# Two-layer autoencoder on one core: logits from fp32 matmuls on four 32-row groups, padded inputs, 8 KB rows

### What is the reference?

```python
# x: (512, 10202) float32, w: (10202, 32) float32, b: (32,) float32
h = sigmoid(x @ w + b)        # (512, 32)
y = sigmoid(h @ w.T)          # (512, 10202)
```

### What was edited?

Logits come from fp32 operands. The vocabulary is padded to 10,240 and dealt on the host in strips of 2,048 columns; each strip has four banks of 512, and bank g of a strip takes partitions 32g to 32g+31 of the transposed w (`wT_sb`) and of h (`h_sb`), in which h stands four times (`join` now has four column groups). Each 512 columns of logits are one fp32 matmul of 32 rows, in a row group of its own. 20 fp32 transposes of 128 columns and three copies on VectorE replace the splits, the 80 bf16 transposes and the ScalarE copies; they finish before the first sum begins. `partial_ps` and `total_ps` now lie in the logits' first buffer, and there are four logits buffers of two banks instead of two. w and bias arrive in one load of 128 rows, x in ten equal 1 MB loads for each half; small loads and the tail load are gone. Loops are written out. Issue order is as before: w, loads of both halves, then stores.

```diff
 import concourse.bass as bass
 from concourse import mybir
 P = 128
+D = 32
 GROUPS = 4
-D = 32
-PARTS = 3
 BATCH, VOCAB = 512, 10202
 HALVES = 2
 HB = BATCH // HALVES
-TILES = -(-VOCAB // P)
-FULL = TILES - 1
...
+BTILES = HB // P
 BANK = 512
+STRIP = GROUPS * BANK
+STRIPS = -(-VOCAB // STRIP)
+BLOCKS = STRIPS * (BANK // P)
+TILES = BLOCKS * GROUPS
+CHUNKS = 10
+CHUNK = TILES // CHUNKS
 PAIR = 2
-PAIR_BUFFERS = 2
-ROUND = 2 * PAIR * BANK
...
+PAIRS = GROUPS // PAIR
+PAIR_BUFFERS = 4
+HALF_PAIRS = BTILES * STRIPS * PAIRS
+PIECES = [(s, s + 1) for s in range(STRIPS)]
+assert CHUNK % GROUPS == 0 and HALF_PAIRS % PAIR_BUFFERS == 0
 F32 = mybir.dt.float32
-BF16 = mybir.dt.bfloat16
 ALU = mybir.AluOpType
 ACT = mybir.ActivationFunctionType
-def autoencoder(nc, x_main, x_tail, w_main, w_tail, bias, y):
+def autoencoder(nc, x, wb, y):
     with ExitStack() as ctx:
         def sb(name, shape, dt=F32):
             return ctx.enter_context(nc.sbuf_tensor(name, shape, dt))
@@ -68,221 +40,150 @@
         def sem(name):
             return ctx.enter_context(nc.semaphore(name))
-        x_sb = sb("x_sb", [P, CHUNKS, CHUNK * HB])
-        y_sb = sb("y_sb", [P, SLOTS, ROUND])
...
+        x_sb = sb("x_sb", [P, TILES * HB])
+        y_sb = sb("y_sb", [P, BTILES, STRIPS * STRIP])
+        wb_sb = sb("wb_sb", [P, TILES * D + 1])
+        wT_sb = sb("wT_sb", [P, BLOCKS * P])
         partial_sb = sb("partial_sb", [P, HB])
-        h_sb = sb("h_sb", [PARTS * D, HB])
-        h_rest = sb("h_rest", [PARTS * D, HB])
...
+        h_sb = sb("h_sb", [P, HB])
+        ident = sb("ident", [P, P])
+        join = sb("join", [P, P])
         warm = sb("warm", [P, 1])
-        join = sb("join", [P, PARTS * D])
         logits_ps = psum("logits_ps", [P, PAIR_BUFFERS, PAIR, BANK])
-        turned_ps = psum("turned_ps", [P, TURN_BUFFERS, BANK])
-        partial_ps = psum("partial_ps", [P, BANK])
-        total_ps = psum("total_ps", [P, BANK])
+        partial_ps = logits_ps[:, 0, 0, 0:HB]
+        total_ps = logits_ps[:, 0, 1, 0:HB]
         w_loaded = sem("w_loaded")
-        w_tail_loaded = sem("w_tail_loaded")
-        w_tail_cleared = sem("w_tail_cleared")
-        bias_loaded = sem("bias_loaded")
         x_loaded = [sem(f"x_loaded{c}") for c in range(CHUNKS)]
         masks_cleared = sem("masks_cleared")
         masks_step = sem("masks_step")
-        w_split = sem("w_split")
-        w_parts_free = sem("w_parts_free")
-        turned_free = sem("turned_free")
-        x_free = sem("x_free")
+        w_turned = sem("w_turned")
+        wT_ready = sem("wT_ready")
+        x_used = sem("x_used")
         partial_copied = sem("partial_copied")
         total_ready = sem("total_ready")
         h_ready = sem("h_ready")
-        h_split = sem("h_split")
         logits_ready = sem("logits_ready")
         logits_free = sem("logits_free")
-        y_stored = [sem(f"y_stored{q}") for q in range(ROUNDS)]
+        y_stored = [[sem(f"y_stored{b}{s}") for s in range(len(PIECES))] for b in range(BTILES)]
         MASK_STEPS = 1 + GROUPS
-        X_DMAS = [1] * (CHUNKS - 1) + [2]
-        def turned(buf):
-            return turned_ps[0:PARTS * D, buf, :].bitcast(BF16)
+        TURNS = [(0, 2), (2, 4), (4, 5)]
         block = ctx.enter_context(nc.Block())
         @block.sync
         def _(sp):
-            sp.dma_start(w_sb[:, 0:FULL * D], w_main[:, :]).then_inc(w_loaded, 16)
-            sp.sem_inc(x_free, CHUNKS)
-            with sp.Fori(0, HALVES) as half:
+            sp.dma_start(wb_sb[:, :], wb[:, :]).then_inc(w_loaded, 16)
+            for half in range(HALVES):
                 for c in range(CHUNKS):
-                    sp.wait_ge(x_free, half * CHUNKS + (c + 1))
-                    first, last = c * CHUNK, min((c + 1) * CHUNK, FULL)
...
+                    if half > 0:
+                        sp.wait_ge(x_used, (half - 1) * CHUNKS + c + 1)
+                    sp.dma_start(x_sb[:, c * CHUNK * HB:(c + 1) * CHUNK * HB],
+                                 x[half, :, c * CHUNK * HB:(c + 1) * CHUNK * HB]).then_inc(x_loaded[c], 16)
+            for half in range(HALVES):
+                for b in range(BTILES):
+                    for s, (first, last) in enumerate(PIECES):
+                        begin, end = first * STRIP, min(last * STRIP, VOCAB)
+                        sp.wait_ge(logits_free, PAIR_BUFFERS + half * HALF_PAIRS
+                                   + (b * STRIPS + last) * PAIRS)
+                        sp.dma_start(y[half, b, :, begin:end],
+                                     y_sb[:, b, begin:end]).then_inc(y_stored[b][s], 16)
+            for b in range(BTILES):
+                for s in range(len(PIECES)):
+                    sp.wait_ge(y_stored[b][s], 16 * HALVES)
         @block.gpsimd
         def _(pool):
-            pool.memset(w_sb[:, FULL * D:TILES * D], 0.0).then_inc(w_tail_cleared, 1)
             pool.memset(ident[:, :], 0.0).then_inc(masks_cleared, 1)
             pool.memset(join[:, :], 0.0).then_inc(masks_cleared, 1)
             pool.wait_ge(masks_cleared, 2)
             pool.affine_select(out=ident[:, :], in_=ident[:, :], compare_op=ALU.not_equal, fill=1.0,
                                base=0, pattern=[[-1, P]], channel_multiplier=1).then_inc(masks_step, 1)
-            join_v = join[:, :].rearrange("p (g d) -> p g d", g=PARTS)
+            join_v = join[:, :].rearrange("p (g d) -> p g d", g=GROUPS)
             for g in range(GROUPS):
                 pool.wait_ge(masks_step, g + 1)
                 pool.affine_select(out=join_v, in_=join_v, compare_op=ALU.not_equal, fill=1.0,
-                                   base=-g * D, pattern=[[0, PARTS], [-1, D]],
+                                   base=-g * D, pattern=[[0, GROUPS], [-1, D]],
                                    channel_multiplier=1).then_inc(masks_step, 1)
         @block.tensor
         def _(pe):
-            pe.sem_inc(w_parts_free, TURN_BUFFERS)
             pe.wait_ge(masks_step, MASK_STEPS)
-            with pe.Fori(0, TURNS // TURN_BUFFERS) as n:
-                for buf in range(TURN_BUFFERS):
...
+            pe.wait_ge(w_loaded, 16)
+            for first, last in TURNS:
+                for k in range(first * (BANK // P), last * (BANK // P)):
+                    bank, at = k // (BANK // P), k % (BANK // P) * P
+                    turn = nc.tensor.transpose(logits_ps[:, bank // PAIR, bank % PAIR, at:at + P],
+                                               wb_sb[:, k * P:(k + 1) * P], ident[:, :])
+                turn.then_inc(w_turned, 1)
+            pe.wait_ge(wT_ready, len(TURNS))
             with pe.Fori(0, HALVES) as half:
+                pe.wait_ge(logits_free, half * HALF_PAIRS + 1)
                 for c in range(CHUNKS):
-                    pe.wait_ge(x_loaded[c], (half + 1) * (16 * X_DMAS[c]))
-                    for i in range(CHUNK):
...
+                    pe.wait_ge(x_loaded[c], half * 16 + 16)
+                    for t in range(c * CHUNK, (c + 1) * CHUNK):
+                        g = t % GROUPS
+                        step = nc.tensor.matmul(partial_ps[g * D:(g + 1) * D, :],
+                                                wb_sb[:, t * D:(t + 1) * D],
+                                                x_sb[:, t * HB:(t + 1) * HB],
                                                 start=t < GROUPS, stop=t >= TILES - GROUPS)
-                    last.then_inc(x_free, 1)
+                    step.then_inc(x_used, 1)
                 pe.wait_ge(partial_copied, half + 1)
-                nc.tensor.matmul(total_ps[0:PARTS * D, 0:HB], join[:, :], partial_sb[:, :],
+                nc.tensor.matmul(total_ps, join[:, :], partial_sb[:, :],
                                  start=True, stop=True).then_inc(total_ready, 1)
-                pe.wait_ge(turned_free, TURN_BUFFERS + TURNS)
-                with pe.Fori(0, BTILES) as btile:
...
+                pe.wait_ge(h_ready, half + 1)
+                for n in range(HALF_PAIRS):
+                    b, j, pair = n // (STRIPS * PAIRS), n // PAIRS % STRIPS, n % PAIRS
+                    pe.wait_ge(logits_free, half * HALF_PAIRS + n + 1)
+                    for i in range(PAIR):
+                        rows = slice((pair * PAIR + i) * D, (pair * PAIR + i + 1) * D)
+                        step = nc.tensor.matmul(logits_ps[:, n % PAIR_BUFFERS, i, :],
+                                                h_sb[rows, b * P:(b + 1) * P],
+                                                wT_sb[rows, j * BANK:(j + 1) * BANK],
+                                                start=True, stop=True)
+                    step.then_inc(logits_ready, 1)
         @block.vector
         def _(dve):
-            def split(whole, rest, parts, done, before):
-                nc.vector.tensor_copy(parts[0], whole).then_inc(done, 1)
...
+            for n, (first, last) in enumerate(TURNS):
+                dve.wait_ge(w_turned, n + 1)
+                nc.vector.tensor_copy(
```

(117 more changed lines are left out.)

22 lines of the change are left out of this document (removed).

### Where does the old version spend its time?

How to read it: one execution, slowest core, us unless ns; L and a number is a source line. 1 busy time by engine, 2 the same in 40 slices (tenths; PEclk the granted TensorE clock), 3 DMA queues, 4 the chain that set the end, 5 groups by cost and what they waited for, 6 DMA issues and landing times.

```text
span 115.4 us, 1949 instructions
## 1 busy us (share of the span) xinstructions
PE 90.4 (78%) x644; PEld 42.2 (37%) x644; DVE 17.6 (15%) x50; ACT 53.5 (46%) x54; POOL 2.0 (2%) x12
## 2 busy tenths in 40 slices
PE   0007776699974599999999999982899999999900
PEld 0006666545531233333433345640333334333300
DVE  0058999600002300000000000015000000000000
ACT  0504677630001034777777772001247777777730
POOL 5000000000000000000000000000000000000000
PEclk9999999999999557999999999999769999999995
DMA  4998999999999999999999999999306999889996
GB/s 88 393 324 346 423 429 431 420 423 425 405 389 420 417 426 426 412 426 412 417 415 423 417 411 417 420 417 416 139 3 272 397 375 409 357 363 409 392 379 267
DMA packets 6367, 43.15 MB, mean 374 GB/s; under 512 B 935, under 2 KB 1115, under 8 KB 1883
## 3 DMA queue, kind: packets, MB, share of 16 engines
q1 hardware_dynamic: 6114, 43.08, 91.4%
q10 hardware_dynamic: 249, 0.01, 0.1%
HBM read 22.20 MB, written 20.89 MB: 373 GB/s over the span
## 4 chain that ended last, share of the span: by engine, by line
PE 60%; DMA 23%; SPq 5%; DVE 3%; issue 3%; ACT 2%; ACTq 0%
PE logits_ps L208 51%; DMA x_sb<-x_tail 23%; PE partial_ps L187 9%; SPq L128 4%; PE total_ps L194 1%; ACT y_sb L283 1%; ACT h_sb L272 1%; DVE partial_sb L242 1%; DVE h_rest L220 1%; DVE h_parts L224 1%; DVE h_parts L222 1%; DVE h_parts L218 1%; SPq L121 0%; SPq L126 0%; SPq L123 0%
## 5 line engine op out<-in xcount | busy, mean ns | idle before, releaser
L208 PE MATMUL logits_ps<-wT_parts,h_parts 96*128 96x512 bf16 x240 | 58.4, 402 | 4.9 <-DVE h_parts L224 4.9
L283 ACT ACTIVATE y_sb<-logits_ps 128x1024 f32 x40 | 40.9, 1023 | 23.6 <-PE logits_ps L208 23.6
L208 PEld LDWEIGHTS logits_ps<-wT_parts,h_parts 96*128 x240 | 22.5, 102 | 40.7 <-issue 12.6
L175 PE MATMUL turned_ps<-ident,w_parts 128*96 128x128 bf16 x80 | 10.8, 317 | 12.7 <-DVE w_parts L224 12.7
L187 PE MATMUL partial_ps<-x_sb,w_sb 128*32 128x256 f32 x320 | 20.0, 411 | 0.7 <-DMA x_sb<-x_tail 0.7
L264 ACT ACTIVATE wT_parts<-turned_ps 96x1024 bf16 x10 | 10.2, 1019 | 9.4 <-PE turned_ps L175 9.4
L187 PEld LDWEIGHTS partial_ps<-x_sb,w_sb 128*32 128x32 f32 x320 | 10.5, 118 | 9.8 <-issue 2.7
L175 PEld LDWEIGHTS turned_ps<-ident,w_parts 128*96 128x96 bf16 x80 | 8.7, 196 | 14.5 <-issue 14.5
L272 ACT ACTIVATE h_sb<-total_ps,bias_sb 96x256 f32<-96x256 f32 x2 | 0.9, 469 | 20.8 <-PE total_ps L194 20.8
L242 DVE COPY partial_sb<-partial_ps 128x256 f32<-128x256 f32 x2 | 0.8, 424 | 52.0 <-PE partial_ps L187 52.0
L220 DVE TENSOR_TENSOR w_rest<-w_sb,w_parts 128x256 f32<-128x256 bf16 x10 | 4.3, 426 | 0.3
(11 more groups left out here) (9 smaller groups left out, 1.4 us busy)
## 6 DMA issues: line engine op xcount, KB each, us to landing
x_sb<-x_main SPq DMA_DIRECT2D x18, 1024.0 KB, 16.2
y<-y_sb SPq DMA_DIRECT2D x16, 1024.0 KB, 9.1
y<-y_sb SPq DMA_DIRECT2D x4, 1005.0 KB, 8.9
x_sb<-x_main SPq DMA_DIRECT2D x2, 896.0 KB, 23.4
w_sb<-w_main SPq DMA_DIRECT2D x1, 1264.0 KB, 5.6
x_sb<-x_tail SPq DMA_DIRECT2D x2, 90.0 KB, 24.5
bias_sb<-bias ACTq DMA_DIRECT2D x3, 0.1 KB, 7.4
w_sb<-w_tail ACTq DMA_DIRECT2D x1, 11.2 KB, 5.7
```

The costliest lines, as they stand in the source:

```text
L175: last = nc.tensor.transpose(turned(buf)[:, i * P:(i + 1) * P], w_parts[:, buf, i, :], ident[:, :])
L208: last = nc.tensor.matmul(logits_ps[:, pair % PAIR_BUFFERS, i, :], h_parts[:, part, bass.ts(btile, P)], wT_parts[:, v:v + BANK], start=par ...
L283: nc.scalar.activation(y_sb[:, btile * ROUNDS + q, pair * PAIR * BANK:(pair + 1) * PAIR * BANK], logits_ps[:, pair % PAIR_BUFFERS, :, :], ...
```

### How fast was the old version?

| What | Value |
|---|---|
| Time, median of 3 runs | 116.34 us (115.94 to 116.92) |
| Profiled execution: its time, its span | 117.22 us, 115.4 us |
| TensorE matmuls busy | 90.4 us, 78% of the span |
| ScalarE busy | 53.5 us, 46% |
| VectorE busy | 17.6 us, 15% |
| HBM read and written | 22.20 MB and 20.89 MB |
| Mean granted TensorE clock | 0.945 |
| Chain that ended last | TensorE 60%, DMA 23%, queue 5% |
| Last load of x, issue to landing (median of two) | 24.5 us |
| Store of 1 MB, issue to landing (median) | 9.1 us |

### What was predicted before the run?

Bytes bound the kernel before up to 80 us, TensorE's logits its end; afterwards DMA would be slowest. 116.34 - 3.2 (hole) - 4.2 (last stretch) = 108.9 us, range 106.8 to 112.0 us.

### Did it help?

The edit saved 5.9% of the run time.

The kernel after takes 109.85 us (median of ten runs, 109.68 to 109.90), the kernel before 117.13 us in the same comparison (115.94 to 119.81). The ratio is 0.941, with an interval of 0.939 to 0.944: faster by 5.9%. The profiled execution took 109.87 us, with a span of 107.9 us against 115.4.

A forecast was written before the change was run, and what follows sets the result against it.

The forecast's parts named there:

- The main cause: End of the kernel before: TensorE's logits, busy 24.75 of 25 us from 85 to 110 us, set it, not bytes.
- The overlap of the row groups: Logits: four fp32 row groups overlap like the column sums, about 0.22 us per 512 columns, 4.4 us per 128-row block.
- The order of the second half: Second half: its 8.8 us of sums and the join fit under the first half's stores; first outputs near 70 us.
- the start and the last store's landing stay: Start and end of the kernel: both stay as before, with no gain or loss counted.
- hidden behind DMA: Split, small loads and bf16 copies: dropping them shortens only what DMA already hides.
- the hole in the kernel before: 80 to 85 us, DMA at 148 GB/s: the hole closes, gaining 3.2 us.
- the thin stretch behind it: 85 to 110 us, DMA at 349 GB/s: the stretch runs full, gaining 4.2 us.
- The strongest rival: Logits: fp32 row groups don't overlap, 0.88 us per 512 columns, kernel about 125 us; chance of slower 0.07.
- ScalarE was to take 10 x 1.02 us: Each 128-row block: ScalarE paces the computation at 10.2 us, below DMA's 12.5 us.

### Why was the prediction right, and where two of its terms cancelled?

The forecast was 108.9 us, with 106.8 to 112.0; the kernel takes 109.85 us. The ratio is 0.941, where the forecast comes to 108.9/116.34 = 0.936.

**The main cause held.** The forecast said that TensorE's logits, not the bytes, set the end of the kernel before. Shown: with two of the three bf16 products left out and nothing else changed, that kernel fell from 116.05 to 112.23 us; with one left out, from 115.72 to 111.94 us. The change takes this work off TensorE's path, and from 80 to 85 us DMA moves 417 GB/s where it moved 148.

**The gain stops at a line.** A strip of 2,048 columns is 1 MB, 2.5 us of DMA at 419 GB/s. Once TensorE and ScalarE make a strip faster than that, and the second half's outputs begin before the first half's stores run out, only DMA counts. In the kernel before three products made a strip in 2.7 us at best (13.52 us for five), and the second half's first output came after the stores had run dry. With one or two products left out a strip took 2.25 us, in both kernels the same, since the kernel with a single product ran at half the clock; so their like times do not show the line. Another run does. The kernel after makes a strip in 1.84 us, ten of them in 18.44 us, and its last output is done at 85.28 us. In the kernel before with a single product and the padded loads a strip took 2.25 us and the last output was done at 96.56 us, 11 us later; yet it took 110.40 us against 109.85.

**The overlap of the row groups held.** The forecast took 0.22 us for 512 columns in fp32 from the sums x·w, whose four column groups work together. With every logits matmul of the kernel after issued twice, 80 matmuls took 18.90 us, 0.236 us each. With all of them on one row group a matmul took 1.69 us at half the clock, so about 0.84 us at the full one, an estimate: the four groups together are at least some 3.6 times as fast, ScalarE's own pace being 0.23 us for 512 columns. TensorEngine Tiling (Array Packing), in the Trainium skill, states under "Theoretical Speedup" up to 4 times for a small dimension of 32; the runs agree with that as a bound.

**The order of the second half held.** The second half's sums were to fit under the first half's stores, first outputs near 70 us: ScalarE starts them at 66.84 us, and ends at 85 us, while DMA runs on past 105.

**Where a step failed: "the start and the last store's landing stay".** The forecast put both at nothing. Neither stayed. The start gained: in the first 10 us DMA moved 3.16 MB instead of 2.67 (the sum over stretches of two microseconds), which is 1.2 us at 419 GB/s, and another 0.3 us came back at 30 to 34 us (422 GB/s against 388), where the tail load of x ended. The runs show about the same price twice: padding and merging the loads took the kernel before from 116.05 to 114.77 us (two executions), and from 112.23 to 110.40 us where one product was used (these two in different comparisons, with narrow ranges). The forecast had seen the small loads and put them down as hidden behind DMA; but DMA itself ran at 258 to 328 GB/s around them, and time in which the bounding resource runs slowly is never hidden. The end lost: from 85 us on only queued stores are left, and the last 3 us move little (97 GB/s from 105 to 106 us, 25 after that). Against 419 GB/s the last 7.9 us lose 2.6 us, where the kernel before lost 1.3 in its last 5.4. It is so wherever queued stores end the kernel: the kernel before with a single product lost 3.8 us behind 100 us. So the sum by the two traces is 3.2 us for the hole in the kernel before (80 to 85 us, at 148 GB/s) and 4.2 for the thin stretch behind it (85 to 110 us, at 349), both as forecast, + 1.5 for the start, - 1.3 for the end: 7.6, beside the spans' 7.5 (115.4 and 107.9). The two missed terms cancelled by luck, and the forecast was nearer than its steps earned. Why the end thins out was not tried.

**The strongest rival was priced too low.** Without overlap the forecast gave about 125 us; with all logits on one row group the kernel took 190.49 us. The granted clock was 0.50 for nearly all of its logits, though TensorE was busy 20.00 of 20 us; the forecast had priced the matmuls at the full clock. TensorE: Matmul & The Clock Gate, in the Trainium skill, says under "What's actually happening" that "activity releases the throttle". Taken alone, that would have given these matmuls the full clock and the kernel about 125 us; here the records show an engine busy all the time at the lower level, and the measurement decides. Had the row groups not overlapped, the error would have been 65 us.

**Smaller terms.** ScalarE was to take 10 x 1.02 us for a block of 128 rows. Twenty activations back to back took 18.44 us, 0.92 each: the mean duration of one (1.02 to 1.13 us) is not its pace, since the next begins before the last has ended. It had no effect, as ScalarE isn't the slowest. The missing splits, the fp32 transposes and the two more buffers leave some 0.6 us between the 110.40 us of the kernel before with a single product and padded loads and 109.85 us, and since these come from different comparisons even that is not shown to be theirs.

**The clock counted before, and not after.** With TensorE on the path a spell of half clock counts: in the profile of the kernel before the same 60 matmuls took 13.52 us at the full clock, and 16.27 and 15.11 us where the mean granted clock was 0.82 and 0.89. Eight of its runs show it too: those with a mean clock of 0.959 to 0.962 took 115.26 to 115.84 us, those with 0.931 to 0.941 took 116.05 to 117.36. The ten runs of the kernel after had mean clocks of 0.81 to 0.85 and differ by 0.2 us; TensorE ran at 0.50 from 30 to 34 us, for instance, while DMA moved 422 GB/s.

### What carries over to other kernels?

Find the resource that must carry a fixed amount (here 43.2 MB at 419 GB/s, 103 us), and add up where it ran below its rate: at the start, in each hole, in thin stretches, at the end; each is a term of its own, and the one with an obvious cause is not the only one. Cutting another engine's work pays until that resource is full, and next to nothing after, so ask first where the line lies: here at 2.5 us for a strip, and going from 2.25 to 1.84 us was worth no more than some 0.6 us. When two variants with unlike work take the same time, look at the clock before calling it a threshold: here half the work ran at half the clock. A mechanism on which a forecast rests, such as the overlap of row groups, should be priced at the lower clock too.

### What did the runs show of the hardware?

- Four fp32 matmuls of 32 rows in different row groups overlapped nearly fully: 0.236 us for 512 columns at the full clock, with ScalarE at almost the same pace, against 1.69 us at half the clock in a single row group.
- One row group used without a break (busy 20.00 of 20 us) left the granted clock at 0.50, the 1.2 GHz level; the same matmuls over four row groups, with as much busy time, ran at 0.98 to 1.00. From 85 to 100 us three bf16 products of 96 rows ran at 0.98 (busy 14.99 of 15 us), two at 1.00 (busy 11.59) and one at 0.50 (busy 10.77).
- Loads and stores mixed, and stores alone, ran at the same 417 to 420 GB/s in the kernel after. In every kernel that ended on queued stores alone the rate fell in the last 3 to 5 us, here to 97 and then 25 GB/s.
